# Score maxima of a graph attention layer in three pieces per head and two PSUM buffers

## What was changed

The columns of a head are cut into three pieces (1067, 1067 and 1066 columns) instead of four of 800. A piece takes three banks, filled by products of 512, 512 and 43 (or 42) columns, and there are two such buffers instead of three. A tile so has 24 pieces. TensorE waits before each piece until the piece two before it has been read. The turning of the next tile's counts goes block by block, one block after each piece, with the 25th behind the last piece, instead of four blocks after a head; a group of four is still reported to ScalarE as one.

```diff
 def score_maxima(nc, counts_dram, queries, keys, maxima, eye):
-    PIECES, BUFFERS = 4, 3
+    PIECES, BUFFERS = 3, 2
     W = -(-N // PIECES)
     MASKS = -(-TILES // 4)
@@
         def buffer(n):
-            at = n % BUFFERS * 1024
+            at = n % BUFFERS * 1536
             return psum[0:TP, at:at + W]
@@
         def _(pe):
-            def turn(i, s, g, first=False):
-
-                if g == 0:
+            def turn(i, s, j, first=False):
+                g = j // 4
+                if j == 0:
                     pe.wait_ge(column_in[s], (i - s) * 8 + 16)
-                if g == 0 and not first:
+                if j == 0 and not first:
                     pe.wait_ge(mask_set, i * MASKS)
-                if g >= 2:
+                if g >= 2 and j % 4 == 0:
                     pe.wait_ge(mask_set, i * MASKS + (g - 1))
-                for j in range(4 * g, min(4 * g + 4, TILES)):
-                    ins = matmul(pe, turn_place(g)[:, (j - 4 * g) * TP:(j - 4 * g + 1) * TP],
-                                 column[:, s, j, :], eye16[:, :], True, True)
-                ins.then_inc(turned, 1)
+                ins = matmul(pe, turn_place(g)[:, j % 4 * TP:(j % 4 + 1) * TP], column[:, s, j, :], eye16[:, :],
+                             True, True)
+                if j % 4 == 3 or j == TILES - 1:
+                    ins.then_inc(turned, 1)
@@
                     for c in range(PIECES):
                         n = h * PIECES + c
 
-                        back = 2 if n < 2 else BUFFERS
-                        pe.wait_ge(piece_done, i * per + (n + 1 - back + BUFFERS))
+                        pe.wait_ge(piece_done, i * per + (n + 1))
@@
                         ins.then_inc(scored, 1)
-                    if next_slot is not None and h < MASKS:
-                        turn(i + 1, next_slot, h)
+                        if next_slot is not None:
+                            turn(i + 1, next_slot, n)
+                            if n == per - 1:
+                                turn(i + 1, next_slot, TILES - 1)
 
             pe.wait_ge(big_set, 2)
-            for g in range(MASKS):
-                turn(0, 0, g, first=True)
+            for j in range(TILES):
+                turn(0, 0, j, first=True)
```

## What the kernel has to compute

```python
q = (feat @ Wq).reshape(N, HEADS, OUT_FEATS)          # N nodes, 8 heads of 16
k = (feat_c @ Wk).reshape(N, HEADS, OUT_FEATS)
e = jnp.einsum('ehd,ehd->eh', k[src], q[dst]) / math.sqrt(OUT_FEATS * HEADS)
m = jax.ops.segment_max(e, dst, num_segments=N)
e_exp = jnp.exp(e - m[dst])
denom = jax.ops.segment_sum(e_exp, dst, num_segments=N)
a = e_exp / denom[dst]
msg = v[src] * a[:, :, None]
```

## Where the time went without the edit

| | before |
|---|---|
| time, median of 3 | 3623.8 us (3602.71 to 3626.05) |
| profiled execution | 3628.0 us, span 3626.2 us |
| mean granted clock of TensorE | 0.81 |
| PE busy over the span | 2805.8 us (77%) |
| VectorE busy over the span | 2736.6 us (75%) |
| ScalarE busy over the span | 1143.0 us (32%) |

### One profiled run, no edit

One profiled execution on the slowest core, in us unless ns is written; L12 is line 12 of the kernel. 1 busy time (PEld: TensorE's weight loads), 2 busy tenths in 40 slices (PEclk: granted clock), 3 DMA queues, 4 the chain that ended last, 5 costly groups with the idle time before them and its releaser, 6 DMA issues. The chain is left out here.

```text
span 3626.2 us, 66835 instructions
## 1 busy us (share of the span) xinstructions
PE 2805.8 (77%) x23581; PEld 1397.8 (39%) x23581; DVE 2736.6 (75%) x6912; ACT 1143.0 (32%) x1679; POOL 229.6 (6%) x52
## 2 busy tenths in 40 slices
PE   0116888886989598988349999999979898998964
PEld 0112333332454344444222222222256666666643
DVE  8888999995119612222339999999979898998976
ACT  0002433332011100000211111111067787787843
POOL 5002000000000000000200000000011121121100
PEclk9997899987979799999655555555589999999987
DMA  0000000004600000000460000000010000000000
GB/s 19 0 0 1 1 1 1 1 1 117 153 1 1 19 19 1 1 1 19 97 98 28 26 30 27 29 28 28 0 40 22 30 30 30 21 30 30 21 8 18
DMA packets 102370, 92.94 MB, mean 26 GB/s; under 512 B 86255, under 2 KB 91561, under 8 KB 101601
## 3 DMA queue, kind: packets, MB, share of 16 engines
q1 hardware_dynamic: 100560, 79.57, 7.8%
q10 hardware_dynamic: 1552, 9.64, 1.7%
HBM read 60.40 MB, written 28.65 MB: 25 GB/s over the span
## 5 line engine op out<-in xcount | busy, mean ns | idle before, releaser
L1651 DVE SCALAR_TENSOR_TENSOR weights<-exps,at_column 128x1024 f32<-128x1024 f32 x625 | 724.3, 1228 | 69.9 <-ACT exps L1636 55.0
L1438 DVE CUSTOM_DVE_ANT_0 lowered<-sm_psum,barred 128x800 f32<-128x800 f32 x800 | 730.9, 985 | 22.8 <-PE sm_psum L670 18.1
L670 PE MATMUL sm_psum<-keys,queries 96*128 96x512 bf16 x1600 | 657.8, 529 | 59.2 <-DVE partial L1438 34.8
L1636 ACT ACTIVATE exps<-at_psum 128x1024 f32<-128x1024 f32 x625 | 640.4, 1025 | 172.2 <-PE at_psum L670 120.3
L670 PE MATMUL count_psum<-wide,narrow 128*128 128x512 f16 (+3 forms) x1432 | 411.2, 338 | 119.9 <-DVE wide L622 98.5
L670 PE MATMUL at_psum<-at_query,keys 99*128 99x128 bf16 x5000 | 401.1, 225 | 54.3 <-POOL at_query L1570 54.3
L622 DVE TENSOR_SCALAR wide<-across,feat 128x512 f16<-128x512 f16 (+3 forms) x1432 | 437.2, 305 | 0.0
L670 PE MATMUL at_psum<-weights,values 128*17 128x128 f32 x10000 | 409.8, 282 | 24.1 <-DVE weights L1651 22.8
L620 DVE TENSOR_SCALAR narrow<-across,feat 128x128 f16<-128x128 f16 x1432 | 367.5, 259 | 0.0
L670 PEld LDWEIGHTS at_psum<-at_query,keys 99*128 99x128 bf16 x5000 | 293.7, 100 | 184.5 <-issue 169.9
L670 PE MATMUL aggregated<-dense,p_parts 128*128 128x512 f16 (+1 forms) x1575 | 324.0, 362 | 2.0 <-DVE p_parts L850 2.0
(11 more groups left out here) (282 smaller groups left out, 2194.8 us busy)
## 6 DMA issues: line engine op xcount, KB each, us to landing
edge_counts<-dense SPq DMA_DIRECT2D x25, 800.0 KB, 9.4
sm_column<-edge_counts SPq DMA_DIRECT2D x25, 800.0 KB, 4.3
at_column<-edge_counts SPq DMA_DIRECT2D x25, 800.0 KB, 4.5
queries<-head_parts SPq DMA_DIRECT2D x6, 800.0 KB, 27.3
keys<-head_parts ACTq DMA_DIRECT2D x6, 800.0 KB, 39.3
head_parts<-parts SPq DMA_DIRECT2D x1, 2400.0 KB, 7.3
head_parts<-parts ACTq DMA_DIRECT2D x1, 2400.0 KB, 27.6
feat<-in_x_t ACTq DMA_DIRECT2D x1, 1600.0 KB
```

The costliest lines, as they stand in the source:

```text
L670: return pe.matmul(out, lhs_t, rhs, start=start, stop=stop, skip_group_check=True)
L1438: dve.tensor_tensor_reduce(lowered[:, n % 2, 0:w], buffer(n)[:, 0:w], barred[:, s, c * W:c * W + w], 1.0, -FMAX, ALU.subtract, ALU.max, pa ...
L1636: act.activation(exps[:, j % UN, :, :], scores_at(j), ACT.Exp, scale=SCORE_SCALE).then_inc(exp_set, 1)
L1651: dve.scalar_tensor_tensor(out=weights[:, u, :, :], in0=exps[:, u, :, :], scalar=FMAX, in1=edges, op0=ALU.min, op1=ALU.mult).then_inc(weig ...
```

## Timing with the edit

The edit cost 1.9% of the run time.

The changed kernel takes 3690.36 us (median of 4 runs, 3681.87 to 3697.03), the kernel before 3624.93 us (4 runs): a ratio of 1.0193, with a 95% interval of 1.0147 to 1.0239. It is slower by 65 us. The profiled execution of after took 3687.78 us, with a span of 3686.0 us; that of before had a span of 3626.2 us.

What follows compares the result with a forecast made beforehand. With two buffers, the refill loop (1.40 us a piece) was to bound the score maxima over VectorE's 1.19. A tile loses 4.6 us and gains 0.6; 4.0 over 25 tiles makes 100 us, hence 3720 us, range 3645 to 3755.

Steps and rivals of the forecast that it cites:

- The main cause: Score maxima: with two buffers a piece's refill must fit within one VectorE piece, where three gave it two; 1.40 us over 1.19.
- VectorE's gain from fewer pieces: Score maxima on VectorE: eight fixed costs fewer per tile, 28.6 us against 29.2, 16 us over 25 tiles.
- The terms of a refill: Score maxima, per piece: 0.05 to 0.06 us until TensorE begins, 1.07 of fill, 0.19 until VectorE starts.
- how they close into a loop: Score maxima: from a VectorE piece's start, 0.08 us until the previous piece's buffer is free, then the refill; together 1.40 us.
- a loss of 4.6 us a tile: Score maxima: 22 pieces a tile each lose 0.21 us, as the first two escape during the reduction and its waits.
- the loss would be 50 us: Score maxima: the loss if VectorE starts 0.1 us after a fill's end in the loop, instead of 0.19.
- The turning does fall in TensorE's slack: Score maxima on TensorE: the turn of counts was claimed to fit in its idle time; no size given.
- The mask of the next tile comes in time: Score maxima: the last mask, finished later now, should still come before the reduction ends; no size given.
- The other side: Score maxima: TensorE granted 2.4 GHz, loop 0.95 us, VectorE sets the pace, time 3608 us; no separate chance given.
- one term nearly twice too large: Score maxima: the loss of 4.6 us a tile from the refill loop of 1.40 us over VectorE's 1.19.

## Review

### Why the prediction was right, and where its sum was not

The forecast was 3720 us (3645 to 3755), slower; measured 3690.36 against 3624.93. The main cause was named rightly: with two buffers the refill of a PSUM buffer is on VectorE's path, and a piece comes every 1.29 us where VectorE by itself needs 1.19. With TensorE's fill cut to 640 of 1067 columns, and pieces, buffers and turning left alone, the stage fell from 799.0 to 735.1 us and the kernel took 3603.95 us; with two buffers instead of three in the old kernel the stage went from 752.0 to 861.6 us.

- VectorE's gain from fewer pieces was forecast as 1.19 us a piece and 16 us in all. Right: with VectorE kept fed, a piece took 1.19 us and the stage 16.9 us less than before.
- The terms of a refill were right: 0.06 us from a free buffer to TensorE's start, 1.07 for the fill, 0.17 to 0.18 to VectorE's start (0.19 forecast).
- The step that was mis-sized is how they close into a loop. The forecast let a buffer come free 0.08 us after the start of the next VectorE piece, and so counted 1.40 us a piece. That holds only while VectorE is kept fed. A buffer is free 1.27 us after the start of its own operation, starved or not; once VectorE starves, that is before or just as the next piece starts. The round is 1.27 + 0.06 + 1.07 + 0.18 = 2.58 us for two pieces, 1.29 a piece; over a tile 1.30 was measured, 23 steps in the 29.92 us from 2002.70 to 2032.62 below. Against a stage in which VectorE is kept fed the forecast counted a loss of 4.6 us a tile; it was 63.9 / 25 = 2.6. So the stage lost 47 us, not 100. The forecast said besides that the loss would be 50 us if VectorE started 0.10 us after a fill and not 0.19; that this is near 47 is luck, since it started 0.18 us after.
- The turning does fall in TensorE's slack: put back into groups it changed the stage by 1.2 us (800.2 us). In the changed kernel's last tile, which turns nothing, the 23 steps take 29.59 us (from 2642.65 to 2672.24) against 29.92, so that all turning costs 8 us of the stage at most.
- The mask of the next tile comes in time, as forecast. ScalarE ends it at 2032.59 + 0.95 = 2033.54, and the reduction ends later, so that VectorE's first piece at 2034.52 comes 0.30 us after the reduction's end (0.35 before). From the changed kernel's timeline:

```profile
2002.70 1.27 DVE L1439 CUSTOM_DVE_ANT_0 lowered<-sm_psum,barred 128x1067 f32<-128x1067 f32 x1 [0.72 <-DVE maxima L1443]
...
2032.59 0.95 ACT L1416 ACTIVATE barred<-sm_psum,big 128x512 bf16<-128x512 f32 x2 [4.56 <-PE sm_psum L670]
2032.62 1.27 DVE L1439 CUSTOM_DVE_ANT_0 lowered<-sm_psum,barred 128x1066 f32<-128x1066 f32 x1
...
2034.04 0.18 DVE L1443 TENSOR_REDUCE maxima<-partial 128x24 f32 x1
...
2034.52 1.27 DVE L1439 CUSTOM_DVE_ANT_0 lowered<-sm_psum,barred 128x1067 f32<-128x1067 f32 x1 [0.31 <-DVE maxima L1443]
```

- The other side, TensorE at 2.4 GHz in the stage, did not come: the granted clock was 0.50 from first to last piece, with TensorE busy for 704.8 of 799.0 us.
- Not foreseen: attention, which the change does not touch, took 827.4 us instead of 810.7. TensorE's clock was granted at a mean of 0.93 there instead of 0.96 (column ahead of the DMA share), for the same work; before and then after:

```profile
2653.90:3464.60 810.70, 744.35 (x15006) 522.37 (x15007) 746.46 (x743) 639.36 (x624) 133.07 (x23) 0.96 0.09 28
```

```profile
2697.20:3524.60 827.40, 758.04 (x15005) 529.21 (x15007) 746.91 (x743) 639.30 (x624) 133.10 (x23) 0.93 0.08 27
```

TensorE waits for the next query in both at 11 repeats of the loop, 43.7 us in all; around each such wait its clock falls to 1.2 GHz, and in the changed kernel it stayed there longer, 113 us of attention in all against 66. With a delay of 3.7 us put ahead of attention in the changed kernel it was 143 us, and attention took 836.7 us: 47 us more at 1.2 GHz went with 16.7 us more of attention, 77 us with 26.0. So the longer attention goes with the time at the lower clock, about a third of a us for each; why that time differs is open. The forecast of +96 us came near the measured +65 with one term nearly twice too large and 16 us from a stage that it had not counted. The range held, the sum did not.

### What to carry to other kernels

With B buffers between two engines, the pace in these kernels was the larger of the consumer's own pace and the whole round (hold, release, fill, start of the consumer) divided by B. The filling engine's own pace would be a third bound; here it did not bind, with 0.89 us a fill and one turn against 1.29. Count the hold from the consumer's own start to its own end, and not from the start of the neighbouring piece. Larger pieces that cost a buffer pay only if that round still fits: here 2.58 us over two buffers against 1.19 gave away 64 us where 17 were to be gained. Take the fill at the clock that the stage grants, 0.50 here, not at full speed.

### What the runs showed of the hardware that was not expected

The time of a stage differed between kernels that share all of its code. Attention, unchanged in all of them, took from 803.3 to 843.8 us, one profiled execution each. Two things moved it. One is the mean granted clock, from 0.96 (810.7 us, before) to 0.91 (836.7 us, changed kernel with the delay ahead of attention). The other is TensorE's stop at each repeat of the loop: 11 stops of 3.3 us (with the fill cut to 640), 4.0 us (before and after) and 7.1 us (three pieces of 1024), where only what lies ahead of it in the program differed. The 7.1 us stop has no releaser in the profile, and attention took 843.8 us with it. The Trainium skill, "Runtime: NRT & Kernel Launch", section "Instruction fetch mechanics", states that a taken branch to code outside the current window of pages makes the sequencer fetch it before it can go on. The stops at the repeats would fit that; no run here isolates it.

TensorE kept 1.2 GHz through the stage, but for a few us at its start in the kernel before, though it was busy 92% of it before (691.0 of 752.0 us) and 88% after, by records whose ends are modelled; in attention, at the same 92% (744.4 of 810.7 us), it was mostly granted 2.4 GHz. A high busy share did not tell the level.

In the kernels with two buffers TensorE starts a fill 0.06 us after its buffer is free, but 0.14 to 0.16 us after it at the first piece of each head. This is so where blocks are turned just before that fill and where none are: with the turning in groups, the first fill of a tile, which has no turning before it, came after 0.14 us as well. In the last tile, whose number is fixed in the program where the others take theirs from the loop, every fill came after 0.06 us. What the engine does in the 0.08 us is not shown.
